# A four-layer graph network on one core: layer-norm variance ahead of the gathered rows, product and scaling last, counting products ahead, and attention's stores issued from SyncE

## The chip, the cores and the metric

The kernel runs on one core of one Trainium2 chip. The metric is the device time of one execution in microseconds (us). Five engines run their own instruction streams and meet at semaphores: TensorE (PE; its weight loads are shown apart as PEld), VectorE (DVE), ScalarE (ACT), GpSimd (POOL) and SyncE (SP). SP, ACT and POOL can issue DMA transfers, and 16 DMA engines carry them.

## The reference, cut to what matters

There are 3,125 nodes of 64 features and 103,125 edges, sorted by destination. Four graph networks follow each other, each with a residual and a layer norm. The first is a GAT with two convolutions; the second has two transformer convolutions; the third is a point transformer; the fourth adds neighbours twice.

```
# GAT, twice ("gat1", "gat2")
e = leaky_relu(alpha_s[src] + alpha_d[dst], 0.2)
w = exp(e - segment_max(e, dst)[dst])
out = segment_sum(w / segment_sum(w, dst)[dst] * h[src], dst)
# point transformer ("pt"): an MLP on 3 numbers per edge
d = gelu(layer_norm(x @ Wd1 + bd1, g1, b1))
d = gelu(layer_norm(d @ Wd2 + bd2, g2, b2))
logits = w1[target] - w2[source] + d
# neighbours ("gc1", "gc2"): sums over edges, weighted by degrees
```

## The kernel before

Each of the five attention passes (`gat1`, `gat2`, `tc1`, `tc2`, `pt`) walks the sorted edges in G = 102 steps. A step takes two stretches of 512 edges at once, one from either half of the edges, so that the 128 partitions hold two times 64 features and the free axis holds 512 edges. Sums and maxima over all edges of a destination are scans along the free axis. The code counts the steps as `c`, and each engine's program is an endless pipeline over them, with three sets of buffers (U = 3), written out by hand.

What one step does, by engine:

- SP (`pass_sp`) loads the list of source nodes `ix` (L505), then waits for the maxima of step c-3 and loads the flags `fl` (L524) and the destination rows `xd` (L528). In the two GAT passes it also loads the MLP's edge numbers (L291); in the other three it writes finished count matrices (L496).
- POOL (`pass_pool`) issues eight indirect DMAs (L557). Each gathers 128 rows of the node table.
- PE (`pass_pe`) transposes the gathered rows of the next step (`turn_sources`, L581 in a GAT pass, L576 and L583 in the others), the destination rows of the step after (`turn_targets`, L592), and transposes finished sums back (`turn_back`, L631, L632, L635; L634 and L635 outside GAT).
- DVE (`pass_dve`) runs, in this order: logits (L721), the spread of the next step's targets (L707), leaky ReLU (L728), the weighing of the step before (L768), the scan of maxima (L742), the denominators of the step before (L776), the differences `dl` (L749), the numerators of the step before (L782), and in a GAT pass a maximum into `M` (L760), whose semaphore is `topped`.
- ACT (`pass_act`) makes the exponentials (L801 to L808), moves the transposed sums from PSUM (`evacuate`, L818) and issues two stores of them to `ends` (L824).

Two more pieces of work ride along. In `gat1` and `gat2` the point transformer's MLP is computed ahead of time, one layer of 512 edges a step: PE's product into the bank `mu` (`mlp_product`, L303), ACT's copy and square (`mlp_keep`, L311, L315), PE's sum of squares into the same bank (`mlp_variance`, L320), ACT's logarithm and exponential (`mlp_root`, L324, L326), DVE's scaling (`mlp_scale`, L331), and on every third step ACT's three gelus between two table loads (`mlp_gelus`, L335 to L345). `mu` is one bank, so a product waits for the scaling before it. In `tc1`, `tc2` and `pt` the edge counts that `gc1` and `gc2` need are built: DVE makes one-hot matrices (`count_build`, L460, L462), PE multiplies them (`count_product`, L474), and DVE adds the product (`count_add`, L485); there are two such slots a step.

After a GAT pass SP moves the last sums between partitions (`merge_sp`, L849, then L854), POOL takes each node's row from `ends` (`take_pool`, L881), and the last three layers of the MLP run by themselves.

Of the kernel before, what the change touches and what calls it, by code (L numbers as in the profile page):

```python
# [22 lines left out]
J = 4  # L23
# [62 lines left out]
def build(nc, a):  # L86
# [25 lines left out]
    with ctx:  # L112
# [294 lines left out]
        def count(kind, it, c):  # L407
            return base(kind) + B * it + c + 1
# [90 lines left out]
        def pass_sp(sp, kind):  # L499

            def load_indices(it, c):
                s = c % U

                need(sp, f"{kind}_gathered{s}", 2 * J * 16 * lap(it, c))
                sp.dma_start(ix[s][:, :], a["src_g"][ds(B * it + c, 1), :, :].rearrange("a p j -> p (a j)")) \  # L505
                    .then_inc(sem(f"indices{s}"), 16)

            for c in range(U):
                load_indices(0, c)
            sp.wait_ge(sem(f"{kind}_spread"), 16 * (NT + 1))  # L510

            def step(it, c, first, last):
                s = c % U
                g = B * it + c
                n = count(kind, it, c)
                if kind in MLP_IN and c % 2 == 0:
                    mlp_load(sp, kind, it, c)
                if c >= U:
                    load_indices(it, c)
                loaded = sem(f"loaded{s}")  # L520
                need(sp, "maxima", n - U)
                need(sp, "values_turned", n - U)
                for h in range(2):
                    sp.dma_start(fl[s][64 * h:64 * h + 64, :], flags[ds(g, 1), h, :].to_broadcast([64, 2 * W])) \  # L524
                        .then_inc(loaded, 16)
                sv = spread.rearrange("(c g j p) f -> c g p j f", c=2, g=G, j=J)
                for h in range(2):
                    sp.dma_start(xd[s][:, :, h, :], sv[h, ds(g, 1)].rearrange("a p j f -> p (a j) f")) \  # L528
                        .then_inc(loaded, 16)
                if kind in ("tc1", "tc2"):  # L530
                    sp.dma_start(ea[s][0:64, :], a["ea32"][ds(g, 1), :, :].rearrange("a p j -> p (a j)")) \
                        .then_inc(loaded, 16)
                if kind == "pt":
                    sp.dma_start(ea[s][:, :], dist[ds(g, 1), :, :].rearrange("a p j -> p (a j)")) \
                        .then_inc(loaded, 16)
                if kind in COUNTED:
                    count_store(sp, kind, it, c, -9)
                    count_store(sp, kind, it, c, -8)

            walk(sp, step, head(kind))  # L540
            if kind in COUNTED:
                for k in range(-7, 0):
                    count_store(sp, kind, 0, G, k - 2)

        def pass_pool(pool, kind):
            pool.wait_ge(sem("tables_written"), 16 * P * (order(kind) + 1))
# [18 lines left out]
        def pass_pe(pe, kind):  # L565
            gat = kind.startswith("gat")
            edge = None if gat else ident if kind == "pt" else we[int(kind == "tc2")]
            ek = 128 if kind == "pt" else 64

            VS = 2  # L570
            banks_s = [pS, pV[2]] if gat else [pS, pS]

            def turn(out, s, half, signal):

                if edge is not None:
                    pe.matmul(out[:, :], edge[0:ek, :], ea[s][0:ek, :], start=True, stop=False)  # L576
                for j in range(J):
                    rows = Gt[s][:, j, :, :].rearrange("p c f -> p (c f)")[:, half:256:2]
                    cols = out[:, T * j:T * j + T]
                    if edge is None:  # L580
                        last = pe.transpose(cols, rows, ident)  # L581
                    else:
                        last = pe.matmul(cols, rows, ident, start=False, stop=(j == J - 1))  # L583
                last.then_inc(sem(signal), 1)

            def turn_targets(it, c):
                s = c % U
                n = count(kind, it, c)
                pe.wait_ge(sem(f"loaded{s}"), loads_before(kind) + 16 * nload(kind) * (lap(it, c) + 1))
                need(pe, "spread_out", n - 1)  # L590
                for j in range(J):
                    last = pe.transpose(pX[:, T * j:T * j + T],  # L592
                                        xd[s][:, j, :, :].rearrange("p c f -> p (c f)"), ident)
                last.then_inc(sem("targets_turned"), 1)

            def turn_sources(it, c):
                s = c % U
                n = count(kind, it, c)
                pe.wait_ge(sem(f"{kind}_gathered{s}"), 2 * J * 16 * (lap(it, c) + 1))
                if gat:  # L600
                    need(pe, "topped", n - 2)
                else:
                    need(pe, "combined", n - 1)
                turn(banks_s[c % 2], s, 0, "logits_turned")
                need(pe, "weighed", n - VS)
                turn(pV[c % VS], s, 1, "values_turned")

            def score(it, c):

                s = c % U  # L610
                n = count(kind, it, c)
                pe.wait_ge(sem("combined"), n)
                need(pe, "differences", n - 1)
                pe.matmul(pR[:, :], bones8[:, :], sr[:, :], start=True, stop=True).then_inc(sem("scored"), 1)  # L614

            def turn_back(it, c, k):

                s = c % U
                n = count(kind, it, c)
                pe.wait_ge(sem("denominated"), n)  # L620
                pe.wait_ge(sem("numerated"), n)
                if gat:
                    pe.wait_ge(sem("topped"), n)
                need(pe, "evacuated", 2 * n - 2 + k)
                out = pN[:, :].rearrange("p (j c h f) -> p j c h f", j=2, c=2, h=2)
                for i in range(2):
                    j = 2 * k + i
                    part = den[s][:, T * j:T * j + T]
                    if gat:

                        pe.matmul(out[:, i, :, 1, :], part, even, start=True, stop=False)  # L631
                        pe.matmul(out[:, i, :, 1, :], M[s][:, T * j:T * j + T], odd, start=False, stop=True)  # L632
                    else:
                        pe.transpose(out[:, i, :, 1, :], part, ident)  # L634
                    last = pe.transpose(out[:, i, :, 0, :], num[s][:, T * j:T * j + T], ident)  # L635
                last.then_inc(sem("turned_back"), 1)

            def step(it, c, first, last):
                if kind in ("tc1", "tc2"):
                    score(it, c)  # L640
                if not (isinstance(it, int) and B * it + c < 2):
                    turn_back(it, c - 2, 1)
                if not last:
                    turn_sources(it, c + 1)
                if kind in COUNTED:
                    count_product(pe, kind, it, c, -1)
                if c + 2 < G:
                    turn_targets(it, c + 2)
                if gat and mlp_here(it, c - 1):
                    mlp_variance(pe, kind, it, c - 1)  # L650
                if gat and mlp_here(it, c):
                    mlp_product(pe, kind, it, c)
                if not first:
                    turn_back(it, c - 1, 0)
                if kind in COUNTED:
                    count_product(pe, kind, it, c, 0)

            turn_targets(0, 0)
            turn_sources(0, 0)
            turn_targets(0, 1)  # L660
            walk(pe, step, head(kind))
            turn_back(0, G - 2, 1)
            turn_back(0, G - 1, 0)
            turn_back(0, G - 1, 1)
            if gat:
                mlp_tail_pe(pe, kind)
# [30 lines left out]
        def pass_dve(dve, kind):  # L697
# [12 lines left out]
            def step(it, c, first, last):  # L710
# [33 lines left out]
                if not first:  # L744
# [3 lines left out]
                need(dve, "rectified", 2 * (n - 1))  # L748
                dve.tensor_tensor(dl[:, :], logit[:, :], Nx[s][:, 0:W], ALU.subtract) \  # L749
                    .then_inc(sem("differences"), 1)  # L750
                if gat and mlp_here(it, c - 1):
                    mlp_scale(dve, kind, it, c - 1)
                if kind in COUNTED:
                    count_add(dve, kind, it, c, -1)
                    count_build(dve, kind, it, c, 1)
# [2 lines left out]
                if gat:  # L758
                    need(dve, "turned_back", 2 * (n - U))
                    dve.tensor_tensor(M[s][:, :], logit[:, :], Nx[s][:, 0:W], ALU.max).then_inc(sem("topped"), 1)  # L760

            def weigh(it, c):
                s = c % U
# [30 lines left out]
        def pass_act(act, kind):  # L794
# [16 lines left out]
            def evacuate(it, c, k):  # L811
# [4 lines left out]
                if k == 0:  # L816
# [1 line left out]
                act.activation(O[s][:, :, 2 * k:2 * k + 2, :],  # L818
                               pN[:, :].rearrange("p (j c f) -> p c j f", j=2, c=2), ACT.Copy) \
                    .then_inc(sem("evacuated"), 1)  # L820
                if k == 1:
                    act.wait_ge(sem("evacuated"), m)
                    for h in range(2):
                        act.dma_start(to[h, ds(B * it + c, 1)].rearrange("a p j f -> p (a j) f"), O[s][:, h, :, :]) \  # L824
# [841 lines left out]
```

## Time and profile before

| what | value |
|---|---|
| median of the runs | 6871.5 us (6868.29 to 6872.67) |
| the profiled execution, its own time | 6874.77 us |
| its span | 6872.9 us |
| mean granted clock of TensorE | 0.81 of 2.4 GHz |
| busy shares of the span | PE 67%, PEld 45%, DVE 72%, ACT 40%, POOL 61% |

A row of a timeline gives the start in us, the duration, the engine (PEld is a weight load, SPq and ACTq are the queues of DMA issues), the line, the operation, what it writes and reads, and in brackets the idle time of the engine ahead of it with what ended it. "issue" means that nothing the profile shows was waited for.

### The profile page before, as it was taken

The numbers are of one execution on the slowest core, as the hardware profiler recorded it, in microseconds if no ns is written. First come the engines' busy times: TensorE is split into PE (matmuls) and PEld (weight loads), VectorE is DVE, ScalarE is ACT, GpSimd is POOL, SyncE is SP. The second block draws the span as 40 slices with busy tenths as digits, with TensorE's granted clock in tenths as the row PEclk, the third lists the DMA queues.
The fourth block names the chain that finished last, engine by engine and source line by source line (L and its number), as shares of the span: only waits on it lengthen the run. The fifth ranks groups of instructions, "written<-read, shape, count | busy, mean of one in ns | idle before, by whom it ended". The sixth has DMA issues, their size and how long they took to land. (4 is left out here: it accounts for less than half of the span.)

```text
span 6872.9 us, 96129 instructions
## 1 busy us (share of the span) xinstructions
PE 4581.5 (67%) x20660; PEld 3108.1 (45%) x20660; DVE 4946.6 (72%) x8350; ACT 2763.5 (40%) x4598; POOL 4186.7 (61%) x4380
## 2 busy tenths in 40 slices
PE   1666666645666666447777756777775577777588
PEld 1454554524454554324444433444443455555355
DVE  4666666655666666659998975999886589889711
ACT  0566656544656566423333322333332233333200
POOL 3756656637666666357777757777765577777500
PEclk9777777766777777669999987999997688888799
DMA  6555555525555555347776755777664577777665
GB/s 211 147 136 139 135 136 139 139 68 131 139 137 136 137 140 137 86 94 179 179 181 173 181 134 137 179 181 180 173 166 110 125 187 189 188 186 190 171 228 208
DMA packets 1543539, 1067.47 MB, mean 155 GB/s; under 512 B 746802, under 2 KB 1360184, under 8 KB 1543344
## 3 DMA queue, kind: packets, MB, share of 16 engines
q1 hardware_dynamic: 846236, 486.00, 26.3%
q0 software_dynamic: 140192, 282.81, 18.3%
q10 hardware_dynamic: 556916, 296.64, 14.6%
q14 instruction: 144, 1.18, 0.1%
q8 instruction: 51, 0.84, 0.1%
HBM read 686.65 MB, written 463.12 MB: 167 GB/s over the span
## 5 line engine op out<-in xcount | busy, mean ns | idle before, releaser
L557 POOL DMA_INDIRECT rows<-table,ix x4080 | 3897.1, 955 | 1750.9 <-issue 1227.9
L818 ACT ACTIVATE rows<-ps 128x512 f32<-128x512 f32 x1020 | 608.9, 597 | 1053.5 <-PE ps L635 1039.1
L634 PE MATMUL ps<-cst,den 128*128 128x128 f32 x1224 | 385.8, 334 | 834.0 <-DVE num L782 740.2
L583 PEld LDWEIGHTS ps<-cst,rows 128*128 128x128 f32 x4896 | 673.1, 205 | 454.9 <-issue 454.9
L801 ACT ACTIVATE arg<-dl 128x512 f32<-128x512 f32 x510 | 318.0, 624 | 1315.4 <-DVE dl L749 1024.2
L707 DVE TENSOR_TENSOR_SCAN ex<-fl,ex,ps 128x512 f32<-128x512 bf16 x510 | 647.3, 1269 | 217.3 <-PE ps L592 217.3
L331 DVE TENSOR_TENSOR scratch<-scratch,ps 128x512 f32<-128x512 f32 x204 | 140.3, 688 | 837.8 <-ACT ps L326 837.5
L583 PE MATMUL ps<-cst,rows 128*128 128x128 f32 x4896 | 742.8, 297 | 0.0
L634 PEld LDWEIGHTS ps<-cst,den 128*128 128x128 f32 x1224 | 197.0, 161 | 1046.5 <-issue 920.4
L635 PE MATMUL ps<-cst,num 128*128 128x128 f32 x2040 | 663.5, 336 | 0.0
L782 DVE TENSOR_TENSOR_SCAN num<-ps,num,pv 128x512 f32<-128x512 f32 x510 | 649.9, 1274 | 0.0
L742 DVE TENSOR_TENSOR_SCAN Nx<-ps,Nx,fl 128x512 f32<-128x512 f32 x510 | 649.2, 1273 | 0.4 <-PE ps L614 0.4
L776 DVE TENSOR_TENSOR_SCAN den<-ps,den,wt 128x512 f32<-128x512 f32 x510 | 640.4, 1256 | 0.0
L631 PE MATMUL ps<-cst,den 128*128 128x128 f32 x1632 | 489.7, 396 | 184.0 <-ACT rows L818 155.0
L485 DVE SCALAR_TENSOR_TENSOR M<-M,same,ps 128x400 f32<-128x400 f32 x610 | 382.6, 627 | 291.1 <-PE ps L474 238.8
L631 PEld LDWEIGHTS ps<-cst,den 128*128 128x128 f32 x1632 | 369.8, 275 | 472.7 <-issue 308.9
L808 ACT ACTIVATE ps<-arg 128x512 f32<-128x512 f32 x510 | 306.9, 602 | 531.6 <-DVE num L782 526.1
L576 PE MATMUL ps<-ea,we 64*128 64x512 f32 x816 | 469.7, 656 | 0.0
L592 PE MATMUL ps<-cst,xd 128*128 128x128 f32 x2040 | 335.8, 292 | 166.5 <-DMA ea<-in_ea 67.8
L632 PE MATMUL ps<-cst,M 128*128 128x128 f32 x1632 | 439.8, 364 | 0.0
L303 PE MATMUL ps<-h1T,wd 7*128 7x512 f32 x204 | 171.1, 931 | 340.4 <-DVE scratch L331 340.4
L635 PEld LDWEIGHTS ps<-cst,num 128*128 128x128 f32 x2040 | 364.2, 179 | 45.0 <-issue 34.1
(266 smaller groups left out, 8246.9 us busy)
## 6 DMA issues: line engine op xcount, KB each, us to landing
ends<-rows ACTq DMA_DIRECT2D x1020, 256.0 KB
fl<-flags SPq DMA_DIRECT2D x1020, 128.0 KB
xd<-spread SPq DMA_DIRECT2D x1020, 128.0 KB
counts<-M SPq DMA_DIRECT2D x610, 200.0 KB
rows<-table,ix POOLq DMA_INDIRECT x4080
TT<-counts SPq DMA_DIRECT2D x12, 3200.0 KB, 10.9
rows<-counts SPq DMA_DIRECT2D x12, 3200.0 KB, 11.2
spread<-arg SPq DMA_DIRECT2D x51, 512.0 KB, 10.8
```

Of the source, the lines that this page charges most:

```text
L557: pool.indirect_dma_start(out=Gt[s][:, j, h, :], out_offset=None, in_=table[:, :], in_offset=on_axis0(ix[s][:, k:k + 1])) \
L576: pe.matmul(out[:, :], edge[0:ek, :], ea[s][0:ek, :], start=True, stop=False)
L583: last = pe.matmul(cols, rows, ident, start=False, stop=(j == J - 1))
L631: pe.matmul(out[:, i, :, 1, :], part, even, start=True, stop=False)
L632: pe.matmul(out[:, i, :, 1, :], M[s][:, T * j:T * j + T], odd, start=False, stop=True)
L634: pe.transpose(out[:, i, :, 1, :], part, ident)
L635: last = pe.transpose(out[:, i, :, 0, :], num[s][:, T * j:T * j + T], ident)
L707: dve.tensor_tensor_scan(ex[s][:, :], fl[s][:, 0:W], pX[:, :], ex[s - 1][:, W - 1:W], ALU.mult, ALU.add).then_inc(sem("spread_out"), 1)
L742: dve.tensor_tensor_scan(Nx[s][:, 1:W + 1], logit[:, :], fl[s][:, W:2 * W], Nx[s - 1][:, W:W + 1], ALU.max, ALU.add).then_inc(sem("maxima" ...
L776: dve.tensor_tensor_scan(den[s][:, :], decay[:, :], wt[:, :], den[s - 1][:, W - 1:W], ALU.mult, ALU.add).then_inc(sem("denominated"), 1)
L782: dve.tensor_tensor_scan(num[s][:, :], decay[:, :], pv[:, :], num[s - 1][:, W - 1:W], ALU.mult, ALU.add).then_inc(sem("numerated"), 1)
L818: act.activation(O[s][:, :, 2 * k:2 * k + 2, :], pN[:, :].rearrange("p (j c f) -> p c j f", j=2, c=2), ACT.Copy) \
```

## The change

On PE, a GAT step now computes the variance of layer c-1 ahead of `turn_sources`, and the MLP's product at the very end, behind the first half of `turn_back`. In the other passes the counting product of slot -1 now stands ahead of `turn_sources`, and that of slot 0 ahead of the first half of `turn_back`. On DVE the scaling moves from ahead of the numerators to behind `M`. In the GAT passes the stores to `ends` leave ACT: SP issues them, for step c-5, at the end of its step c, and the last five behind the loop. Nothing is removed and no amount of work changes.

```diff
+            def store(it, c):
+                s = c % U
+                sp.wait_ge(sem("evacuated"), 2 * count(kind, it, c))
+                for h in range(2):
+                    sp.dma_start(to[h, ds(B * it + c, 1)].rearrange("a p j f -> p (a j) f"), O[s][:, h, :, :]) \
+                        .then_inc(sem(f"stored{s}"), 16)
...
+                if kind in MLP_IN and not (isinstance(it, int) and B * it + c < 5):
+                    store(it, c - 5)
                 if kind in COUNTED:
...
+            for c in range(G - 5, G):
...
+                if kind in MLP_IN:
+                    store(0, c)
# pass_pe, step
                     turn_back(it, c - 2, 1)
+                if kind in COUNTED:
+                    count_product(pe, kind, it, c, -1)
+                if gat and mlp_here(it, c - 1):
+                    mlp_variance(pe, kind, it, c - 1)
                 if not last:
                     turn_sources(it, c + 1)
-                if kind in COUNTED:
-                    count_product(pe, kind, it, c, -1)
                 if c + 2 < G:
                     turn_targets(it, c + 2)
-                if gat and mlp_here(it, c - 1):
-                    mlp_variance(pe, kind, it, c - 1)
+                if kind in COUNTED:
+                    count_product(pe, kind, it, c, 0)
+                if not first:
+                    turn_back(it, c - 1, 0)
                 if gat and mlp_here(it, c):
                     mlp_product(pe, kind, it, c)
-                if not first:
-                    turn_back(it, c - 1, 0)
-                if kind in COUNTED:
-                    count_product(pe, kind, it, c, 0)
# pass_dve, step
-                if gat and mlp_here(it, c - 1):
-                    mlp_scale(dve, kind, it, c - 1)
...
                     dve.tensor_tensor(M[s][:, :], logit[:, :], Nx[s][:, 0:W], ALU.max).then_inc(sem("topped"), 1)
+                    if mlp_here(it, c - 1):
+                        mlp_scale(dve, kind, it, c - 1)
# pass_act, evacuate
-                if k == 1:
+                if k == 1 and not gat:
```

PE in a GAT step before, from the end of `turn_back(c-2, 1)`: the gathered rows, the targets, the variance of the layer before, this step's product, and the beginning of `turn_back(c-1, 0)`.

```order
L635 MATMUL ps<-cst,num 128x2x64
L581 MATMUL ps<-cst,rows 128x128 x8
L592 MATMUL ps<-cst,xd 128x128 x4
L320 MATMUL ps<-msq,cst 128x512
L303 MATMUL ps<-scratch,wd 128x512
L631 MATMUL ps<-cst,den 128x2x64
```

The same step after the change, where line numbers behind the new code are 15 higher (L646, L647, L650 are `turn_back`):

```order
L650 MATMUL ps<-cst,num 128x2x64
L320 MATMUL ps<-msq,cst 128x512
L596 MATMUL ps<-cst,rows 128x128 x8
L607 MATMUL ps<-cst,xd 128x128 x4
L646 MATMUL ps<-cst,den 128x2x64
L647 MATMUL ps<-cst,M 128x2x64
L650 MATMUL ps<-cst,num 128x2x64
L646 MATMUL ps<-cst,den 128x2x64
L647 MATMUL ps<-cst,M 128x2x64
L650 MATMUL ps<-cst,num 128x2x64
L303 MATMUL ps<-scratch,wd 128x512
```

The variance now stands ahead of the gathered rows, and the product behind the whole of `turn_back(c-1, 0)`.

DVE in a GAT step before, from the scan of maxima to the next step's spread:

```order
L742 SCALAR_TENSOR_TENSOR Nx<-ps,Nx,fl 128x512
L776 SCALAR_TENSOR_TENSOR den<-ps,den,wt 128x512
L749 TENSOR_TENSOR dl<-ps,Nx 128x512
L331 TENSOR_TENSOR scratch<-scratch,ps 128x512
L782 SCALAR_TENSOR_TENSOR num<-ps,num,pv 128x512
L760 TENSOR_TENSOR M<-ps,Nx 128x512
L721 TENSOR_TENSOR sr<-ps,ex 128x512
```

And after:

```order
L757 SCALAR_TENSOR_TENSOR Nx<-ps,Nx,fl 128x512
L791 SCALAR_TENSOR_TENSOR den<-ps,den,wt 128x512
L764 TENSOR_TENSOR dl<-ps,Nx 128x512
L797 SCALAR_TENSOR_TENSOR num<-ps,num,pv 128x512
L773 TENSOR_TENSOR M<-ps,Nx 128x512
L331 TENSOR_TENSOR scratch<-scratch,ps 128x512
L736 TENSOR_TENSOR sr<-ps,ex 128x512
```

The scaling has moved two places down, behind the numerators and `M`.

SP at the end of a GAT pass after the change: its last loads, the stores of the last six steps, and then the two transfers of `merge_sp`. Before, L849 (now L864) stood directly behind the last `xd`.

```order
L505 DMA ix<-in_src_g 128x8
L533 DMA fl<-flags 64x1024 x2
L537 DMA xd<-spread 128x4x64 x2
L514 DMA ends<-rows 128x4x128 x12
L864 DMA mgb<-mg 64x3
L869 DMA ends<-mw 64x1 x2
```

The move of the last sums now queues behind the store of the last step.

## Rows read from the trace of the kernel before

**Rows 1.** Busy time by stretch, inside gat1 and inside tc1; columns as named.

```profile
core 0: us, PE busy (x) PEld busy (x) DVE busy (x) ACT busy (x) POOL busy (x), PEclk, DMA share, GB/s
500.00:1350.00 850.00, 576.04 (x2444) 422.94 (x2443) 574.11 (x750) 517.46 (x795) 522.81 (x547) 0.73 0.53 137
...
3100.00:4050.00 950.00, 704.92 (x3496) 440.82 (x3496) 870.43 (x1661) 329.50 (x554) 702.62 (x739) 0.98 0.72 179
```

**Rows 2.** The scan of maxima, pass by pass: durations, first and last start.

```profile
L742 DVE TENSOR_TENSOR_SCAN Nx<-ps,Nx,fl x102: 1268/1275/1285, 187.4 to 1426.0; 128x512 f32<-128x512 f32 x102
...
L742 DVE TENSOR_TENSOR_SCAN Nx<-ps,Nx,fl x102: 1267/1276/1284, 1590.4 to 2828.9; 128x512 f32<-128x512 f32 x102
...
L742 DVE TENSOR_TENSOR_SCAN Nx<-ps,Nx,fl x102: 1262/1271/1285, 3038.9 to 4075.5; 128x512 f32<-128x512 f32 x102
...
L742 DVE TENSOR_TENSOR_SCAN Nx<-ps,Nx,fl x102: 1266/1270/1285, 4201.3 to 5252.3; 128x512 f32<-128x512 f32 x102
...
L742 DVE TENSOR_TENSOR_SCAN Nx<-ps,Nx,fl x102: 1264/1271/1280, 5420.5 to 6475.6; 128x512 f32<-128x512 f32 x102
```

**Rows 3.** Waits inside gat1, 500 to 1350 us: total us, times, longest.

```profile
DVE scratch L331 <- ACT ps L326: 275.9, 68, 6.8
...
POOL rows L557 <- DMA ix<-in_src_g: 171.6, 46, 7.3
```

**Rows 4.** The same stretch, waits of SP's DMA queue.

```profile
SPq L524 <- DVE Nx L742: 581.7, 68, 11.6
```

**Rows 5.** Timeline of a gelu step of gat2 and the step behind it.

```profile
2103.66 0.80 PE L631 MATMUL ps<-cst,den 128*128 128x128 f32 x2 [0.78 <-ACT rows L818]
...
2104.86 1.28 ACT L335 ACT_TABLE_LOAD   x1
...
2105.95 1.92 PE L581 MATMUL ps<-cst,rows 128*128 128x128 f32 x8
...
2108.50 1.02 PE L320 MATMUL ps<-msq,cst 128*128 128x512 f32 x2
...
2111.45 0.69 ACT L324 ACTIVATE msq<-ps,epsc 128x512 f32<-128x512 f32 x1 [1.16 <-issue]
...
2112.80 0.69 DVE L331 TENSOR_TENSOR scratch<-scratch,ps 128x512 f32<-128x512 f32 x1 [6.79 <-ACT ps L326]
...
2113.64 2.04 PE L303 MATMUL ps<-scratch,wd 128*128 128x512 f32 x2 [4.12 <-DVE scratch L331]
...
2114.60 0.67 DVE L760 TENSOR_TENSOR M<-ps,Nx 128x512 f32<-128x512 f32 x1
...
2125.23 0.69 DVE L331 TENSOR_TENSOR scratch<-scratch,ps 128x512 f32<-128x512 f32 x1 [3.98 <-ACT ps L326]
...
2127.03 0.67 DVE L760 TENSOR_TENSOR M<-ps,Nx 128x512 f32<-128x512 f32 x1
```

**Rows 6.** The same timeline: SP's loads of a step, and POOL's gathers.

```profile
2119.66 1.13 SPq L524 DMA_DIRECT2D fl<-flags  x2
...
2121.25 0.95 POOL L557 DMA_INDIRECT rows<-table,ix  x1 [0.31 <-issue]
...
2123.48 0.36 SPq L505 DMA_DIRECT2D ix<-in_src_g  x1
...
2129.39 0.94 POOL L557 DMA_INDIRECT rows<-table,ix  x1 [7.19 <-DMA ix<-in_src_g]
```

**Rows 7.** Timeline of a tc1 step, PE.

```profile
3504.53 1.12 PE L576 MATMUL ps<-ea,we 64*128 64x512 f32 x2
...
3508.82 0.50 PE L474 MATMUL ps<-sl,low 128*128 128x400 f16 x2
```

**Rows 8.** The same step, DVE.

```profile
3509.47 0.63 DVE L485 SCALAR_TENSOR_TENSOR M<-M,same,ps 128x400 f32<-128x400 f32 x1 [0.51 <-PE ps L474]
```

**Rows 9.** Timeline of the end of gat1, DVE.

```profile
1443.78 0.15 DVE L678 TENSOR_TENSOR mw<-mgb,crossb 64x1 f32<-64x1 f32 x1 [4.31 <-DMA mgb<-mg]
...
1477.82 0.76 DVE L1069 TENSOR_TENSOR scratch<-TT 125x576 f32<-125x576 f32 x1 [5.79 <-DMA dist<-ea]
```

**Rows 10.** The same end, ACT.

```profile
1443.67 0.94 ACTq L824 DMA_DIRECT2D ends<-rows  x2
```

More of the change, by code:

```diff
@@ L506, in load_indices @@
                     .then_inc(sem(f"indices{s}"), 16)
+            to = ends.rearrange("(c g j p) f -> c g p j f", c=2, g=G, j=J)
+            def store(it, c):
[4 more added lines that the diff above has]
+                        .then_inc(sem(f"stored{s}"), 16)
             for c in range(U):
@@ L540, in pass_sp @@
             walk(sp, step, head(kind))
-            if kind in COUNTED:
-                for k in range(-7, 0):
-                    count_store(sp, kind, 0, G, k - 2)
+            for c in range(G - 5, G):
+                if kind in COUNTED:
+                    for k in (2 * (c - G) + 3, 2 * (c - G) + 4):
+                        if k < 0:
+                            count_store(sp, kind, 0, G, k - 2)
+                if kind in MLP_IN:
+                    store(0, c)
         def pass_pool(pool, kind):
@@ L642, in step @@
                     turn_back(it, c - 2, 1)
+                if kind in COUNTED:
+                    count_product(pe, kind, it, c, -1)
+                if gat and mlp_here(it, c - 1):
+                    mlp_variance(pe, kind, it, c - 1)
                 if not last:
                     turn_sources(it, c + 1)
-                if kind in COUNTED:
-                    count_product(pe, kind, it, c, -1)
                 if c + 2 < G:
                     turn_targets(it, c + 2)
-                if gat and mlp_here(it, c - 1):
-                    mlp_variance(pe, kind, it, c - 1)
+                if kind in COUNTED:
+                    count_product(pe, kind, it, c, 0)
+                if not first:
+                    turn_back(it, c - 1, 0)
                 if gat and mlp_here(it, c):
                     mlp_product(pe, kind, it, c)
-                if not first:
-                    turn_back(it, c - 1, 0)
-                if kind in COUNTED:
-                    count_product(pe, kind, it, c, 0)
             turn_targets(0, 0)
```

## The prediction

> **What bounds the kernel now.** I read the stretches first, then the passes, then the waits, then one step.
>
> The busy time by stretch [rows 1] shows no full engine in a GAT pass: in 850 us of gat1 DVE is busy 574, PE 576, POOL 523 and ACT 517. In tc1 DVE is busy 870 of 950. So a GAT pass is held by a loop of waits, and the others are close to an engine's limit.
>
> The scan of maxima runs once a step, so its first and last start give each pass's pace [rows 2]: over 101 steps gat1 takes 1238.6 us (12.26 a step), gat2 1238.5, tc1 1036.6 (10.26), tc2 1051.0 (10.41), pt 1055.1 (10.45).
>
> All passes gather alike: eight indirect DMAs a step, each 0.95 us of POOL and then 0.30 us in which it waits for nothing that the profile shows [rows 6]. That is 8 x 1.25 = 10.0 us, a floor that tc1 nearly reaches and the GAT passes miss by 2.26 us. In gat1 POOL even waits for its index lists, 171.6 us in 46 waits [rows 3]. But SP, which loads them, itself stands waiting for the maxima for 581.7 us in 68 steps [rows 4]: POOL is held back by the steps, not the reverse.
>
> What holds the steps is the wait of the scaling: DVE stands 275.9 us in 68 steps, 4.06 a step, until ACT's exponential has landed [rows 3]. One step shows it [rows 5]. From one `M` to the next are 2127.03 - 2114.60 = 12.43 us, of which 3.98 are that wait: DVE needs 8.45 for its own work. In the gelu step ahead of it the wait is 6.79 (start 2112.80). Upstream, PE transposes sums back (2103.66), gathered rows (2105.95) and targets, and only then computes the variance (2108.50); ACT puts the table loads and gelus (from 2104.86), the evacuation and two store issues (1.16 us of "issue") ahead of the logarithm at 2111.45. PE then waits 4.12 us for the scaling before the product (2113.64). Numerators, `M` and the whole next step queue behind the scaling on DVE.
>
> **The change part by part.**
>
> *MLP chain, GAT passes.* The variance of c-1 needs only the square that ACT made in step c-1, so ahead of the gathered rows it runs 2.55 us earlier (2108.50 - 2105.95) [rows 5], and no longer waits for this step's weighing or spread. The scaling falls behind numerators and `M`, so those two, about 1.8 us of DVE, cover part of its wait, and `topped` no longer waits for it. The product, behind the first `turn_back`, no longer holds that back; it becomes later itself, and ACT's copy with it.
>
> Does the chain now fit? Go round from the end of a scaling: hand-over 0.15, product 2.04 (its slow length), copy and square 2 x 0.69 (ACT's logarithm has the same shape), variance again 2.04, logarithm and exponential 1.38, five more hand-overs of about 0.1: 7.5 us, against DVE's 8.45. On every third step the gelu block stands in it: from 2104.86 to the evacuation, which ends 1.16 us ahead of 2111.45 and takes 0.60, are 4.83 us, so 12.3. Three steps are 2 x 8.45 + 12.3 = 29.2 us, under POOL's 30.0. POOL becomes the bound, by little: I take tc1's pace, 10.26, whose gathers are the same and whose POOL hardly waits. Gain 202.0 in gat1 and 201.9 in gat2: **403.9 us**. Bounds: POOL's bare floor (1010 us a pass) gives 457; pt's pace 367.
>
> *Stores to SP.* The issues go off ACT, 1.16 us a step ahead of the logarithm; that is inside the sum above. SP takes them on out of 581.7 / 68 = 8.55 us of waiting a step [rows 4]. Behind the store on SP stand the next step's index list, flags and rows. Its wait, for an evacuation that ACT does in step c-3, comes due close to the maxima of c-3 that SP has just waited for, and up to a gelu block (4.83) later. The index list now also has 512 KB of stores ahead of it in its queue, as much as flags and rows together. Now it is issued 3.8 us after the flags and lands about 5.9 later [rows 6]. At twice the landing (11.8), with 1.2 of issues and a gelu block's wait, the way from one maxima to POOL's start is 3.8 + 1.2 + 4.83 + 11.8 = 21.6 us; the gathers take 10.0, and from the last gather to the maxima I allow 9 (an estimate: 2.55 for rows and targets on PE, half of DVE's 8.45, and 2 for the landing). That is 40.6 over the four steps that lie between (SP runs three ahead), against 40.0 at POOL's floor, but 35.8 in the two other steps of three, 37.4 in the mean. So hidden, without much to spare.
>
> Here a rule of the Trainium skill speaks against the change. Row: the list lands 5.9 us after its issue behind this step's flags and rows [rows 6]. Rule, in "DMA: Bandwidth & Descriptors", section "Queues, rings and completion order": each DMA engine takes turns between the queue rows that have work, and within one row consumes descriptors in order, so SP's stores take a place ahead of SP's lists that ACT's did not. By it the landing grows; by the rows alone it might not. Both leave the sum unchanged as long as four steps cover it, and it is priced as a rival below.
>
> *End of a GAT pass.* SP's move of the last sums now queues behind the store of step 101. In gat1 that store was issued at 1443.67 [rows 10], while DVE had waited for the moved sums since 1443.78 - 4.31 = 1439.47 [rows 9]. So they leave about 4.2 us and two issues (1.2) later, and perhaps a little slower: 6 us, between 4 and 12. The tail is on the path: ACT's last MLP layers follow the merge's exponential, and DVE waits 5.79 us for their last store before it goes on [rows 9]. **+12 us** for two passes; ACT has two issues less, which I leave out.
>
> *Counting, three passes.* In tc1 the slot's product came behind 4.29 us of gathered rows (3504.53 to 3508.82) [rows 7] and DVE stood 0.51 us for it [rows 8]. Ahead of them it is there in time; the gathered rows start about 1.1 us later (the wait for DVE's addition, and the product), two steps ahead of where they are weighed, so that costs nothing. DVE gets 0.5 us a step free, but POOL's 10.0 stays. What can be won is what these passes lie over it: 26.6 + 41.0 + 45.1 = 112.7 us. From nothing to all; I take half, since DVE is late in part because PE falls to its lower clock: **56 us**.
>
> Sum on the profiled execution's own time: 6874.8 - 403.9 - 56 + 12 = **6427 us**. The median of the runs is 3.3 us lower, within its run-to-run range, so I leave it.
>
> **The rivals.**
>
> 1. *PE becomes the bound.* In the GAT passes TensorE's granted clock is 0.73, in tc1 0.98 [rows 1]; so PE runs between 1.2 and 2.4 GHz there. With slow lengths only, a step is two times `turn_back` 2.29, rows and targets 2.55, product and variance 2 x 2.04 = 11.2 us [rows 5]. For: the product is now the last of a long row on PE, and a slow PE lengthens the chain too. Against: 8.5 us at the present clock mix (576 / 68), and the long waits, behind which it slows, go. Time: gat1 and gat2 gain 2 x 107 = 215; 6874.8 - 215 - 56 + 12 = 6616. A mixture with POOL's bound lies near 6520.
> 2. *The wait moves to the index lists.* Then the GAT passes stay at their pace and only the counting helps: 6874.8 - 56 + 12 = 6831. For: the shared queue, and 40.6 of 40.0 in a gelu step. Against: SP's 8.55 us of idle time a step.
> 3. *The counting brings nothing*, as POOL's floor holds: 6483.
> 4. *Slower.* SP is one queue in order: if the way from one maxima to the next but three exceeds 4 x 12.26 = 49.0 us, the GAT passes go slower than now. That is 8.4 us more than my worst sum of 40.6, in every step; at 13 us a step, 0.74 x 202 = 150 us more: 6874.8 + 150 - 56 + 12 = 6981. Only lists that land more than 20 us after their issue do it.
>
> **How the numbers follow.** POOL-bound GAT passes with some of the counting 0.52, without it (rival 3) 0.24, PE or a mixture 0.15, index lists 0.05, slower 0.03, nothing at all 0.01. The likeliest gives 6427. Its own bounds are 6874.8 - 457 - 113 + 8 = 6313 and 6874.8 - 367 + 24 = 6532; both low ends together are improbable, so I start at 6365, and go to 6560 to take in rival 3 with its bounds and the lighter half of rival 1. A measurement of this kernel can tell about 0.2% (14 us) from no change. Faster 0.95, same 0.02, slower 0.03: all cases but the last two lie far below.
>
> **What would show it.** In the profile after: 10.1 to 10.5 us between scans of maxima in gat1 and gat2; the scaling's wait down from 4.06 to under 1.5 us a step; POOL's wait for lists in gat1 down from 171.6 to under 40 us; the GAT passes' clock above 0.73; DVE's wait for the counting product gone in tc1, pt's pace under 10.3; the move of the last sums about 6 us later after the last numerators. I am wrong if the GAT pace stays over 10.8 with PE or the scaling's wait filling the step, or if POOL waits for lists as now.

## The result, and the profile after

| | before | forecast | after |
|---|---|---|---|
| median of the runs, us | 6872.09 (6868.29 to 6879.12) | 6427 (6365 to 6560) | 6298.29 (6297.02 to 6302.05) |
| ratio to before | | 0.935 | 0.9165, 95% interval 0.9149 to 0.9181 |
| us a step, gat1 and gat2 | 12.26, 12.26 | 10.26 | 10.01, 10.00 |
| us a step, tc1, tc2, pt | 10.26, 10.41, 10.45 | half of the way to 10.0 | 9.96, 9.96, 9.94 |

The change gains 574 us, more than the forecast's range allowed; 6298 lies 67 us under its lower end. The profiled execution has a span of 6295.2 us, 577.7 less than before.

The scan of maxima pass by pass (line, engine, operation, count, shortest, median and longest in ns, first and last start); these answer to [rows 2]:

```profile
L757 DVE TENSOR_TENSOR_SCAN Nx<-ps,Nx,fl x102: 1267/1273/1284, 187.2 to 1198.3; 128x512 f32<-128x512 f32 x102
...
L757 DVE TENSOR_TENSOR_SCAN Nx<-ps,Nx,fl x102: 1267/1273/1284, 1364.4 to 2374.1; 128x512 f32<-128x512 f32 x102
...
L757 DVE TENSOR_TENSOR_SCAN Nx<-ps,Nx,fl x102: 1262/1269/1278, 2587.4 to 3592.9; 128x512 f32<-128x512 f32 x102
...
L757 DVE TENSOR_TENSOR_SCAN Nx<-ps,Nx,fl x102: 1262/1269/1278, 3718.9 to 4725.0; 128x512 f32<-128x512 f32 x102
...
L757 DVE TENSOR_TENSOR_SCAN Nx<-ps,Nx,fl x102: 1261/1269/1278, 4892.0 to 5896.4; 128x512 f32<-128x512 f32 x102
```

Subtract the spans of [rows 2]: gat1 227.5 us shorter, gat2 228.8, tc1 31.1, tc2 44.9, pt 50.7. That is 456.3 in the GAT passes and 126.7 in the three others, 583.0 in all. What lies ahead of, between and behind the passes grew by 5.3. All five passes now walk at nearly the same pace, 9.94 to 10.01 us a step, whatever else they compute.

Busy time by stretch, one inside gat1 and one inside tc1 (to [rows 1]):

```profile
core 0: us, PE busy (x) PEld busy (x) DVE busy (x) ACT busy (x) POOL busy (x), PEclk, DMA share, GB/s
500.00:1150.00 650.00, 476.55 (x2326) 343.71 (x2325) 545.57 (x712) 482.61 (x752) 492.53 (x517) 0.85 0.66 170
3100.00:3580.00 480.00, 412.93 (x1811) 243.45 (x1811) 443.08 (x857) 169.53 (x285) 362.89 (x382) 0.89 0.72 183
```

POOL shows 492.5 of 650 us busy, and yet it is full: its gathers take 0.95 us, and between any two lie 0.30 us of "issue". The waits of the gat1 stretch (total us, times, longest; to [rows 3]) say so:

```profile
POOL rows L572 <- issue: 152.7, 501, 0.3
PE ps L596 <- DMA rows<-table,ix: 132.7, 52, 5.4
PEld ps L596 <- DMA rows<-table,ix: 108.5, 39, 5.9
ACT rows L833 <- PE ps L650: 101.5, 58, 6.0
DVE scratch L331 <- ACT ps L326: 71.1, 23, 5.0
```

492.5 + 152.7 + 4.9 (the wait for lists, below) are 650.1 of 650 us. DVE's wait for the exponential has gone from 4.06 us a step to 71.1 / 65 = 1.1, and a new wait stands above it: PE waits for the gathered rows, in 52 of 65 steps. The steps are held back by POOL now, no longer POOL by the steps. The rest of POOL's waits there, and SP's (to [rows 4]):

```profile
POOL rows L572 <- DMA ix<-in_src_g: 4.9, 16, 0.3
```

```profile
SPq L533 <- DVE Nx L757: 248.9, 65, 4.7
SPq L514 <- ACT rows L833: 61.9, 22, 4.6
```

SP still waits 248.9 / 65 = 3.83 us a step for the maxima, besides 61.9 / 65 = 0.95 in which its stores wait for the evacuation.

One step that is not a gelu step, in gat2 (start, duration, engine, line; to [rows 5]):

```profile
1736.50 0.69 DVE L331 TENSOR_TENSOR scratch<-scratch,ps 128x512 f32<-128x512 f32 x1 [3.19 <-ACT ps L326]
...
1737.33 1.10 PE L303 MATMUL ps<-scratch,wd 128*128 128x512 f32 x2
...
1740.49 1.13 PE L320 MATMUL ps<-msq,cst 128*128 128x512 f32 x2
...
1741.65 0.69 ACT L324 ACTIVATE msq<-ps,epsc 128x512 f32<-128x512 f32 x1 [0.18 <-PE ps L320]
1742.37 0.60 ACT L326 ACTIVATE ps<-msq 128x512 f32<-128x512 f32 x1
...
1742.84 1.23 PE L596 MATMUL ps<-cst,rows 128*128 128x128 f32 x8 [1.22 <-DMA rows<-table,ix]
...
1744.27 0.66 DVE L773 TENSOR_TENSOR M<-ps,Nx 128x512 f32<-128x512 f32 x1
1744.85 0.67 DVE L331 TENSOR_TENSOR scratch<-scratch,ps 128x512 f32<-128x512 f32 x1
```

From scaling to exponential the chain takes 1742.97 - 1736.50 = 6.47 us; DVE reaches its next scaling only at 1744.85, 8.35 after the last, and finds the exponential there (no bracket). The chain fits under DVE's own work, and both under POOL's ten.

### The profile page after: what moved, and what is told of

Its sections match the earlier page's. It is cut to its first block and busy times, and to the rows that moved or that the text cites. A ratio compares the mean times of both kernels' runs of the same rounds, so it can differ in the third digit from the quotient of the medians.

```text
span 6295.2 us, 96272 instructions
## 1 busy us (share of the span) xinstructions
PE 4495.7 (71%) x20660; PEld 2925.5 (46%) x20660; DVE 4915.9 (78%) x8350; ACT 2747.7 (44%) x4598; POOL 4175.7 (66%) x4380
## 5 line engine op out<-in xcount | busy, mean ns | idle before, releaser
L598 PEld LDWEIGHTS ps<-cst,rows 128*128 128x128 f32 x4896 | 755.4, 227 | 495.2 <-issue 495.2
L598 PE MATMUL ps<-cst,rows 128*128 128x128 f32 x4896 | 834.1, 322 | 0.0
L596 PE MATMUL ps<-cst,rows 128*128 128x128 f32 x1632 | 317.5, 354 | 428.7 <-DMA rows<-table,ix 427.0
L650 PE MATMUL ps<-cst,num 128*128 128x128 f32 x2040 | 558.6, 289 | 0.0
L596 PEld LDWEIGHTS ps<-cst,rows 128*128 128x128 f32 x1632 | 263.9, 215 | 595.1 <-DMA rows<-table,ix 389.7
L591 PE MATMUL ps<-ea,we 64*128 64x512 f32 x816 | 510.8, 709 | 23.6 <-DMA rows<-table,ix 23.2
L649 PE MATMUL ps<-cst,den 128*128 128x128 f32 x1224 | 335.5, 300 | 259.1 <-DVE num L797 156.6
L607 PE MATMUL ps<-cst,xd 128*128 128x128 f32 x2040 | 373.0, 315 | 167.0 <-DMA ea<-in_ea 68.1
L646 PE MATMUL ps<-cst,den 128*128 128x128 f32 x1632 | 393.8, 329 | 92.7 <-ACT rows L833 69.5
L646 PEld LDWEIGHTS ps<-cst,den 128*128 128x128 f32 x1632 | 299.6, 228 | 275.5 <-ACT rows L833 171.0
L649 PEld LDWEIGHTS ps<-cst,den 128*128 128x128 f32 x1224 | 178.0, 145 | 509.4 <-issue 300.2
L607 PEld LDWEIGHTS ps<-cst,xd 128*128 128x128 f32 x2040 | 299.4, 168 | 170.3 <-DMA ea<-in_ea 69.5
L647 PE MATMUL ps<-cst,M 128*128 128x128 f32 x1632 | 361.0, 307 | 0.0
## 6 DMA issues: line engine op xcount, KB each, us to landing
rows<-counts SPq DMA_DIRECT2D x12, 3200.0 KB, 11.2
```

Of the source, the lines that this page charges most:

```text
L607: last = pe.transpose(pX[:, T * j:T * j + T], xd[s][:, j, :, :].rearrange("p c f -> p (c f)"), ident)
```

## Is GpSimd the floor? Two experiments on its gathers

Ahead of the change eight gathers a step were a floor that nothing reached in the GAT passes. Whether it is the bound now, one more gather a step tells; ten fewer at the start of each pass show what the gathers ahead of the first step cost.

**A ninth gather a step**, into a tile that nobody reads, added to the changed kernel (the waits of SP and PE for the gathers count it too):

```diff
+                pool.indirect_dma_start(out=ninth[s][:, :], out_offset=None, in_=table[:, :],
+                                        in_offset=on_axis0(ix[s][:, 0:1])) \
+                    .then_inc(sem(f"{kind}_gathered{s}"), 16)
```

> The changed kernel with a ninth gather in each of the 510 steps, into a tile that nobody reads, so one more issue on GpSimd and one more transfer a step. Theory (GpSimd's eight issues, 8 x 1.25 us, set the pace of all five passes): each step becomes 1.25 us longer, the pace 11.25 in every pass, and the time 6298 + 510 x 1.25 = 6936 us (6880 to 6960). Rival A (the chain on ACT, DVE and TensorE is as long as GpSimd's 10.0, so that both hold the pace): nearly the same, 6900 to 6960. Rival B (the pace is another engine's or the DMA's, and GpSimd only runs along): less than half of it, under 6620, with GpSimd busy in a larger share of the step.

6919.9 us (6912.86 to 6920.35), 1.0067 (1.0045 to 1.009) of before. That is 621.6 us above the changed kernel, 1.22 us for each of the 510 steps, as the theory said (and rival A, which it can't be told from here; rival B is out). gat1's maxima:

```profile
L761 DVE TENSOR_TENSOR_SCAN Nx<-ps,Nx,fl x102: 1269/1276/1284, 190.3 to 1324.3; 128x512 f32<-128x512 f32 x102
```

1134.0 / 101 = 11.23 us a step, nine times 1.248; the five passes lie between 11.15 and 11.25. One gather a step costs more than the whole change brought (622 against 574 us).

Rival A is not settled by this run, but the rows of the changed kernel speak against it in the GAT passes: there PE waits for POOL's rows in most steps, and POOL waits 4.9 us in 650 for its lists and otherwise for nothing but its own "issue". In tc1 the two are closer: POOL is as full (711.0 us busy and 224.1 of "issue" in the 940 from 2640 us), but DVE too is busy 876.3 of these 940. The ninth gather adds a transfer as well as an issue, and this run can't part the two; but POOL's pitch was the same 1.25 us before, with 137 GB/s in gat1 [rows 1, rows 6] instead of 170.

**Fewer gathers**: the changed kernel without the ten gathers at each pass's start whose rows are all padding (no node reads those rows; their tiles are zeroed once), and with SP's move of the last sums ahead of a GAT pass's last store:

```diff
+                        if h and isinstance(it, int) and it == 0 and J * c + j < PADDED:
+                            continue
...
+                    if c == G - 1:
+                        move_last(sp, kind)
                     store(0, c)
```

> The changed kernel without the ten gathers at each pass's start whose 128 edges are all padding (their transposed rows keep older finite values, no node reads them), and with SP's move of the last sums ahead of the GAT passes' last store. Theory (POOL's gathers bound every pass): ten gathers of 1.25 us less in each of five passes are 62 us, the earlier move 2 x 2.7 us; less some 3 us for clearing the buffers once: 6225 to 6245. Rival (the passes are bound by DVE and the chains at nearly the same pace): 0 to 20 us less, 6280 to 6300.

6238.0 us (6233.34 to 6243.9), 0.9077 (0.9055 to 0.9098) of before, some 60 us below the changed kernel, as foreseen. It is the fastest version of this study. The paces stay 9.94 to 9.97, since the steps behind the first three still gather eight times: this run says what a gather ahead of the first maxima costs, not what sets the pace. The profiled executions differ by 58.2 us. Of these, 6.5 lie ahead of gat1's first maxima, and 7.5 and 7.6 between the last maxima of a pass and the first of the next behind tc1 and tc2. Behind gat1 and gat2 it is 13.7 and 13.8, and there the earlier move of the sums is in it: DVE waits 2.44 us for it behind gat1, against 7.09 in the changed kernel. So 50 gathers at 1.25 (62.5 us) are not the whole account; the two parts were not run apart.

## The counting passes: three experiments

**Both counting products moved**, in the kernel before, nothing else:

```diff
+                if kind in COUNTED:
+                    count_product(pe, kind, it, c, -1)
                 if not last:
                     turn_sources(it, c + 1)
-                if kind in COUNTED:
-                    count_product(pe, kind, it, c, -1)
...
+                if kind in COUNTED:
+                    count_product(pe, kind, it, c, 0)
                 if not first:
                     turn_back(it, c - 1, 0)
-                if kind in COUNTED:
-                    count_product(pe, kind, it, c, 0)
```

> The kernel before with the two counting products moved ahead and nothing else. Theory (DVE's wait for the product was what kept tc1, tc2 and pt above POOL's floor): all three go to 9.95 to 10.05 us a step and the time falls by the 127 us that the three passes gained in the changed kernel: 6735 to 6755. Rival (the three passes gained from what the GAT part left behind, such as TensorE's clock or the state of the buffers): 6815 to 6872.

6755.0 us, 0.9819 (0.9797 to 0.984): 122 us less than the 6877.2 of the kernel before, measured beside it. Paces 12.28, 12.24, 9.92, 9.97, 9.98. Nearly the whole gain of the three passes (126.7) comes from this part, and it is more than twice what I took.

**Only slot -1**, the first of the two pieces above:

> The kernel before with only the count product of slot -1 moved ahead of the gathered rows; that of slot 0 stays last. Theory (the counting passes were held by DVE's wait for this slot's product, 0.5 us a step, and end at GpSimd's 10.0 without it): tc1, tc2 and pt come to 10.0 to 10.1 a step, the time 6872 minus 95 to 125, so 6747 to 6777; attention's passes stay at 12.26. Rival (both slots matter alike): 6800 to 6825, pace near 10.2.

6767.6 us (6754.85 to 6771.7), 0.9843 (0.9819 to 0.9867), 100 us less than the 6867.9 measured beside it. Paces of tc1, tc2 and pt 9.95, 10.07 and 10.00.

**Only slot 0**, the second:

> The kernel before with only the count product of slot 0 moved, ahead of the first step of turning back; that of slot -1 stays behind the gathered rows. Theory (DVE had this product in time already): no gain, 6855 to 6885, tc1 at 10.2 to 10.3; DVE's wait for the product of slot -1 stays at about 0.5 us a step. Rival (both slots matter alike): 6800 to 6825. Rival 2 (it delays turning back and so the evacuation, which nobody waits for): 6865 to 6885.

6881.9 us (6866.97 to 6893.19), 1.0017 (1.0000 to 1.0034): no gain. Paces of tc1, tc2 and pt 10.17, 10.22 and 10.74. pt is 0.3 us a step slower than before, more than it varies in the runs below that leave it as it was (10.31 to 10.52); no run explains that. DVE's waits in tc1, 3100 to 4050 us: in the kernel before, then with slot -1 moved, then with slot 0.

```profile
DVE M L485 <- PE ps L474: 68.8, 83, 6.6
```

```profile
DVE M L485 <- DMA counts<-M: 36.4, 31, 2.1
DVE ex L707 <- PE ps L592: 26.4, 16, 3.0
```

```profile
DVE M L485 <- PE ps L474: 59.7, 75, 2.1
```

With slot -1 moved the wait for PE's product is gone; with slot 0 moved it is still there. The theory held: one of the two moves carries it. Slot 0's adds about 20 us only where slot -1's is made too (122 against 100), near what these runs can tell.

## The MLP's three moves: five experiments

**All three**, in the kernel before (stores on ACT, counting as it was):

```diff
                     turn_back(it, c - 2, 1)
+                if gat and mlp_here(it, c - 1):
+                    mlp_variance(pe, kind, it, c - 1)
...
-                if gat and mlp_here(it, c):
-                    mlp_product(pe, kind, it, c)
                 if not first:
                     turn_back(it, c - 1, 0)
+                if gat and mlp_here(it, c):
+                    mlp_product(pe, kind, it, c)
...
                     dve.tensor_tensor(M[s][:, :], ...
+                    if mlp_here(it, c - 1):
+                        mlp_scale(dve, kind, it, c - 1)
```

(each also taken from where it stood)

> The kernel before with the MLP's new order alone (variance ahead of the gathered rows, product behind the turn-back, scaling behind M); the stores stay on ACT and the counting as it was. Theory (the order frees the GAT steps, POOL's gathers bound them then): gat1 and gat2 fall from 12.26 to between 10.0 and 10.4 us a step, since ACT's two issues are 1.16 us more on a chain that has little to spare; time 6420 to 6500. Rival (the stores on ACT are what held the chain): the GAT passes stay at 11 us or above, time above 6620.

6428.7 us, 0.9341 (0.9312 to 0.937): 448 us less. Paces 10.05 and 10.06 in the GAT passes, the others as before. So the three moves by themselves do nearly all of what the GAT passes gain (456.3 in the changed kernel).

Then each alone.

**The variance alone** (first piece):

> The kernel before with only the variance moved ahead of the gathered rows; product, scaling, stores and counting as before. Theory (the late variance is the main cause of the scaling's wait): of the 448 us that the three MLP moves gave together, more than half comes back here, GAT pace 10.3 to 11.2, time 6470 to 6660. Rival (the scaling's place on DVE, with numerators and M queued behind it, is the main cause): under 150 us, above 6720.

6679.1 us, 0.9725 (0.9701 to 0.9748): 196 us less; paces 11.25 and 11.31. The paces lie above the 10.3 to 11.2 named and the time 19 us above its range: less than half of the 448 us that the three moves give comes back, so the variance's place is not the main cause by that measure, and it is more than the rival's 150.

**The scaling alone** (third piece):

> The kernel before with only the scaling moved behind numerators and M. Theory (variance is the main cause; the place hides at most the 1.8 us of those two): 50 to 250 us, 6620 to 6820, GAT pace 11.2 to 12.0. Rival (the place is the main cause): over 300 us, under 6570.

6909.0 us, 1.0053 (1.0034 to 1.0072): 34 us more, where 50 to 250 less were expected; paces 12.36 and 12.33, which account for about half of the 34.

**The product alone** (second piece):

> The kernel before with only the product moved behind the first half of the turn-back. Theory: the turn-back no longer waits for the scaling, but the product, and with it ACT's copy and square, come up to 2.3 us later on the chain that bounds the step: between 100 us slower and 100 us faster, 6770 to 6970. Rival (it alone frees the step): under 6650.

7000.8 us, 1.0186 (1.0153 to 1.022): 126 us more, beyond the range named; paces 12.89 and 12.81.

Alone they are worth -196, +34 and +126, which adds up to -36; together -448. The gat2 timeline of the product alone shows where the product gets stuck:

```profile
2122.32 0.69 DVE L331 TENSOR_TENSOR scratch<-scratch,ps 128x512 f32<-128x512 f32 x1 [7.04 <-ACT ps L326]
...
2122.92 1.28 DVE L782 TENSOR_TENSOR_SCAN num<-ps,num,pv 128x512 f32<-128x512 f32 x1
2124.12 0.67 DVE L760 TENSOR_TENSOR M<-ps,Nx 128x512 f32<-128x512 f32 x1
...
2124.39 0.79 PE L631 MATMUL ps<-cst,den 128*128 128x128 f32 x2 [6.34 <-issue]
...
2126.68 1.92 PE L303 MATMUL ps<-scratch,wd 128*128 128x512 f32 x2
```

The turning back needs the numerators, and these still stand behind the scaling on DVE. PE idles 6.34 us, turns back from 2124.39, 0.19 us after the numerators' end, and only then computes the product: 4.36 us after the scaling began, against 0.84 before [rows 5]. It is not this step's `M` that it waits for, as the next expectation has it: `M` still runs when PE starts. "issue" in the bracket means here a wait whose releaser the profile doesn't show. The scaling alone fails the other way round: it now stands behind `M`, but the turning back still stands behind the product, which waits for the scaling as long as before (gat1 with the scaling alone, 500 to 1350 us; 221.1 us in 68 waits before):

```profile
PE ps L303 <- DVE scratch L331: 214.8, 67, 6.3
```

So the two should help only as a pair.

**Scaling and product, the variance as before** (second and third piece):

> The kernel before with the scaling behind the numerators and M, and the product behind the first turning back, while the variance stays behind the gathered rows. Alone these two cost 34 and 126 us. Theory (they only work together: the product can go last without holding the turning back only if M, for which the turning back waits, no longer stands behind the scaling): clearly faster than before, 6872 minus 250 to 400, so 6470 to 6620, a pace of 10.3 to 11.0 in attention's passes. Rival (the effects add up): 6872 + 34 + 126 = 7030, pace near 13. Rival 2 (the early variance is what all of it needs; without it the two change little): 6840 to 6920, pace near 12.3.

6421.4 us (6403.26 to 6443.3), 0.9346 (0.9312 to 0.9379): 447 us less, against a sum of +160 for the two alone, and more than the 250 to 400 I had named. gat1's maxima, and the first waits of DVE and PE for the chain in gat1, 500 to 1150 us:

```profile
L742 DVE TENSOR_TENSOR_SCAN Nx<-ps,Nx,fl x102: 1269/1278/1289, 186.9 to 1203.0; 128x512 f32<-128x512 f32 x102
```

```profile
POOL rows L557 <- issue: 150.9, 495, 0.3
...
DVE scratch L331 <- ACT ps L326: 111.1, 49, 3.5
...
PE ps L303 <- DVE scratch L331: 62.9, 47, 1.9
```

10.06 us a step, the same as with all three. The early variance takes some of DVE's remaining wait away (111.1 us here, 88.6 in 23 waits with all three moves), but POOL hides that: once the pair is in, the variance's place is worth nothing that can be measured; without the pair it is worth 196 us.

## The stores: two experiments

**The stores on SP alone**, in the kernel before:

```diff
+                if kind in MLP_IN and not (isinstance(it, int) and B * it + c < 5):
+                    store(it, c - 5)
...
-                if k == 1:
+                if k == 1 and not gat:
```

> The kernel before with the GAT stores issued from SP and nothing else. Theory (stores are a small part): ACT loses 1.16 us of issues a step, but only the 72 us of the logarithm's waits that ended in issue can come back, less about 5 us at the two ends: 6795 to 6877. Rival (stores on ACT held the chain): at least half of the GAT gain, 228 us: under 6650.

6759.4 us, 0.9831 (0.9791 to 0.987): 118 us less, more than I had allowed. Paces 11.75 in both GAT passes, which is 103 us of it; tc1, tc2 and pt, whose code is as before, were 31 us shorter in the profiled execution, as they vary from run to run. In gat1, 500 to 1150 us:

```profile
DVE scratch L331 <- ACT ps L326: 191.4, 55, 5.4
...
POOL rows L572 <- DMA ix<-in_src_g: 106.9, 48, 4.5
```

191.4 / 55 = 3.5 us a step of waiting against 4.06 [rows 3], and 0.51 us off the step: ACT's two issues stood in the chain, and somewhat less than half of their 1.16 us [rows 5] comes back.

**The changed kernel with the stores left on ACT**:

> The changed kernel with the stores back on ACT: MLP order and counting only. Theory: GAT passes at POOL's floor or slightly above it (10.0 to 10.3), the ends of the passes some 5 us shorter: 6290 to 6360. Rival (stores matter much once the order is new): above 6400.

6307.6 us, 0.9167 (0.9146 to 0.9188), against 0.9165 (0.9149 to 0.9181) with them on SP. So in the whole change this part is worth nothing that can be told from none: alone it shortens the chain, but with the pair of moves the chain is already under POOL's floor.

## Why the prediction was wrong, point by point

**What bounds the kernel: right.** The GAT passes were held by the loop through the scaling, and POOL's eight gathers were the floor under it. Both show: the loop opened, and every pass came down to that floor.

**GAT passes: the mechanism right, the size off.** The step that failed is the term "I take tc1's pace, 10.26, whose gathers are the same and whose POOL hardly waits". tc1's 10.26 was not the pace of a pass that POOL bounds. In tc1 DVE's own work [rows 1] and its wait for PE's product (68.8 us, shown above) fill 939 of 950 us, 0.74 us a step of it the wait, which the GAT passes don't have. And POOL did wait there, 0.19 us a step for its lists, most of the 0.26 by which tc1 missed the floor (before, 3100 to 4050 us):

```profile
POOL rows L557 <- DMA ix<-in_src_g: 17.7, 13, 5.3
```

With the MLP's order alone the GAT passes came to 10.05 while tc1 stayed at 10.27 in the same execution. The floor was the value to take, and the prediction had worked it out as its bound, 457 us; measured were 456.3 where 403.9 was forecast, 52 us more. That the two agree so closely is in part luck: gat1's 816 gathers start from 158.9 to 1188.0, which is 10.10 us a step and not 10.0, and the maxima made up for it by catching up with them, as told next.

**Counting passes: right in kind, wrong in reason and size.** The step that failed is "I take half, since DVE is late in part because PE falls to its lower clock". Half was 56 us; measured were 126.7, 71 more. DVE was late because of the place of one product, and slot -1 alone brings most of it. The clock did not hold it: in tc1 it stood at 0.98 already before [rows 1], and at 0.89 in the profile after, lower, and the pass is shorter all the same. Even the bound of 112.7 was passed by 14 us. It took 10.0 us for each of the 101 steps between the first and the last maxima; but the gathers run ahead of the maxima, and that lead shrinks within a pass. The gathers of tc1 in the changed kernel (count, shortest, median and longest in ns, first and last start):

```profile
L572 POOL DMA_INDIRECT rows<-table,ix x816: 938/945/1084, 2554.7 to 3578.1; - x164
```

That is 10.05 us a step. The first gather leads the first maxima (2587.4) by 32.7 us, of which 8.75 lie between the first and the last gather of that step, so the step's last gather leads by 24; the last gather of the pass leads the last maxima (3592.9) by 14.8. Some 9 us less lead over 101 steps are 0.09 a step, and the maxima come every 9.96.

**Variance, product and scaling as a unit: right, but not as each was argued.** The prediction opened with 2.55 us for the variance. That is real by itself (196 us), but the pair of the other two carries the GAT passes' gain with or without it. The prediction said of the two what each frees; that neither works without the other it did not see.

**Stores: right in the sum.** They hid, with SP's wait still 3.83 us a step. Their gain by itself, 118 us, lies inside the chain that the other moves shorten anyway. The rule of the Trainium skill that spoke against this part ("DMA: Bandwidth & Descriptors", section "Queues, rings and completion order": in order within one queue row) did not decide: POOL's wait for lists went from 171.6 us in 850 [rows 3] to 4.9 in 650. Whether the lists landed later behind the stores stays open: none of POOL's 16 waits for them there was longer than 0.3 us.

**End of a GAT pass: right in kind, +12 forecast, +5 measured.** The move of the last sums, and DVE's wait for it, first before, then after (to [rows 9]):

```profile
1439.56 0.50 SPq L849 DMA_DIRECT2D mgb<-mg  x1
```

```profile
1194.15 20.64 SPq L514 DMA_DIRECT2D ends<-rows  x8
1214.83 0.55 SPq L864 DMA_DIRECT2D mgb<-mg  x1
1217.28 0.15 DVE L693 TENSOR_TENSOR mw<-mgb,crossb 64x1 f32<-64x1 f32 x1 [7.09 <-DMA mgb<-mg]
```

DVE waits 7.09 us instead of 4.31, so 2.8 more, not 6. The delay itself came as forecast: before, the move left 0.09 us after DVE's wait began at 1439.47, now it leaves 4.64 after (1217.28 - 7.09 = 1210.19), so 4.55 later where 4.2 to 5.4 were forecast. What the forecast had the wrong way round is the transfer: DVE goes on 2.45 us after the issue, against 4.22 before, where "perhaps a little slower" was allowed for. Why it became shorter no run shows. From the last maxima to the next pass's first are 1.7 us more behind gat1 and 3.3 behind gat2. The fewer-gathers version, which moves the sums ahead of the last store, waits 2.44 behind gat1.

**The rivals.** None came. PE as the bound (rival 1) went the other way: the clock in gat1 rose from 0.73 to 0.85 as the long waits went. Lists as the new wait (rivals 2 and 4) did not show. Of the signs named, the scaling's wait, the lists' wait, the clock, the counting wait and pt's pace came as said; the paces of gat1 and gat2 fell just under the 10.1 named as their low end.

**The range.** It began at 6365 because both low ends together looked improbable. They were not independent: both were POOL's floor, and all five passes met it. Even 6313, with both low ends, lies 16 us above the 6297 of the profiled execution, nearly all of it the counting bound's 14.

## What to carry to other kernels

Where an engine's own issue rate gives a floor, and the change opens the wait above it, take the floor itself for every stage that has the same floor. Don't take the pace of the neighbour that is nearest to it until you have said what holds that neighbour back. Low ends that come from one cause belong in the range together. Moves along one loop of waits don't add up: ask of each what it still waits for with the others undone. Two that cost 34 and 126 us alone gave 447 together; the early variance and the stores on SP, worth 196 and 118 alone, added nothing that could be measured on top.

## What the runs showed of the hardware that I had not expected

GpSimd's pitch of 1.25 us for a gather of 128 rows stays the same beside 137 GB/s of traffic in all (gat1 before [rows 1], [rows 6]) and beside 170 and 183 (gat1 and tc1 after): eight a step give 9.94 to 10.01 us, nine give 11.15 to 11.25. The engine reads as 76% busy (492.5 of 650 us) while it is full, since the 0.30 us between two gathers count as "issue". And TensorE's granted clock went both ways in one kernel: from 0.73 to 0.85 in gat1, where waits of about 4 us a step for the scaling went, and from 0.98 to 0.89 in tc1. Why it fell there is not shown. PE now waits for DVE's addition instead of DVE for PE; the row that shows it, 2640 to 3580 us:

```profile
PE ps L474 <- DVE M L485: 71.1, 80, 2.5
```

But PE's waits together got shorter, not longer: 138.0 us in these 940, against 243.8 in the 950 from 3100 us before.
